# Two attention chunks of the next tile between the small layers of the third network, and a later cast

### What does this kernel compute?

```python
xn = layernorm(x)                                   # x: [8, 4096, 1024]
# attention branch: recurrence over time, dense layer, 5-tap convolution per feature
s_t = a*s_{t-1} + (1-a)*xn_t;   s = s @ W.T + b + depthwise_conv5(xn) + conv_b
# feed-forward branch: three cycles of one coupling net (1024->1024->512->256->1, Gelu, sigmoid)
gf = global_net(mean over time of xn)
out = xn
for _ in range(3):
    tf = coupling_net(out)
    out = out + (0.1 + r*(0.7*gf + 0.3*tf - 0.5)*2) * twist(out)   # twist swaps and signs quarters
y = x + s * silu(out)
```

### What was edited?

Chunks 0 and 1 of tile k+1 move from the start of iteration k+1 into iteration k: chunk 0 after layer 4 of the next first network, chunk 1 between layers 3 and 4 of the third network. Their PSUM bank is booked accordingly. The wait for the halo moves from before the eight state matmuls of chunk 0 to before its convolution. On ScalarE the cast of x for tile k+1 moves from before to after the Gelus of layer 2.

```diff
     for k in range(NT):
         if k > 0:
-            place(("a", k, 0), 0)
             place(("a", k, 1), 1)
...
             place(("l4", k + 1, 0), 6)
+            place(("a", k + 1, 0), 0)
         place(("l4", k, 2), 7)
...
                     evict(k, 1)
-                    if k + 1 < NT:
-                        cast_x(k + 1)
                 gelu2(k, 1, 0)
                 gelu2(k, 1, 1)
+                if 1 <= k < NT - 1:
+                    cast_x(k + 1)
                 gelu3(k, 1)
...
                 if e == 0:
                     pe.wait_ge(s_sv, k + 1)
-                    pe.wait_ge(s_halo, k + 1)
                 o = bank[:, (e % 2) * TT:(e % 2 + 1) * TT]
                 for c in range(NCH):
                     pe.matmul(out=o, lhsT=wtsb[:, c, e * P:(e + 1) * P], rhs=svb[:, c, :],
                               start=(c == 0), stop=False)
+                if e == 0:
+                    pe.wait_ge(s_halo, k + 1)
                 for t in range(5):
...
-                cut = [0, 4, 5, 6] if k + 1 < NT else [0, 4, 4, 4]
+                cut = [2, 4, 5, 6] if k + 1 < NT else [2, 4, 4, 4]
...
                 if k + 1 < NT:
                     layer4(k + 1, 0)
+                    attention(k + 1, 0)
                 layer3(k, 2)
+                if k + 1 < NT:
+                    attention(k + 1, 1)
                 layer4(k, 2)
```

### What did one profiled run look like?

One profiled execution on the slowest core, in us unless ns is written; L12 is line 12 of the kernel. 1 busy time (PEld: TensorE's weight loads), 2 busy tenths in 40 slices (PEclk: granted clock), 3 DMA queues, 4 the chain that ended last, 5 costly groups with the idle time before them and its releaser, 6 DMA issues.

```text
span 776.9 us, 16257 instructions; the slowest of 8 cores (770.1 to 776.9 us)
## 1 busy us (share of the span) xinstructions
PE 639.4 (82%) x5536; PEld 528.1 (68%) x5536; DVE 640.8 (82%) x996; ACT 541.0 (70%) x1084; POOL 69.4 (9%) x112
## 2 busy tenths in 40 slices
PE   0345575789899999999998999899989998999860
PEld 0133353578787878888787878787878787878640
DVE  1698564388979897989898989898989899988857
ACT  0015511487979796979697969796979697969662
POOL 5000000000101010101010100110010101010000
PEclk9968885799999999999999999999999999999985
DMA  8996992302352535363636362536354535440622
GB/s 145 316 268 205 291 215 69 55 16 66 65 163 63 163 68 164 62 169 64 169 56 173 60 176 56 157 75 163 68 138 95 151 82 130 103 109 2 164 54 109
DMA packets 28240, 95.50 MB, mean 123 GB/s; under 512 B 2304, under 2 KB 16640, under 8 KB 19200
## 3 DMA queue, kind: packets, MB, share of 16 engines
q0 software_dynamic: 4896, 35.13, 25.3%
q1 hardware_dynamic: 23264, 59.33, 22.7%
HBM read 67.68 MB, written 16.81 MB: 109 GB/s over the span
## 4 chain that ended last, share of the span: by engine, by line
PE 74%; DVE 9%; ACT 6%; issue 5%; DMA 5%; DVEq 0%; ACTq 0%; SPq 0%
PE pb L983 21%; PE pb L949 19%; PE pb L1017 15%; PE pb L1020 9%; PE pb L997 5%; DMA xr<-x_n 5%; DVE bnst L628 3%; PE pb L1005 2%; ACT h L477 2%; DVE scanb L706 1%; ACT h L483 1%; PE pb L929 1%; ACT h L470 1%; DVE wtsb L717 0%; ACT L435 0%
## 5 line engine op out<-in xcount | busy, mean ns | idle before, releaser
L983 PE MATMUL pb<-h,w2b 128*128 128x256 bf16 x1536 | 182.1, 277 | 8.4 <-ACT h L470 8.0
L983 PEld LDWEIGHTS pb<-h,w2b 128*128 128x128 bf16 x1536 | 151.6, 99 | 31.9 <-issue 12.2
L1017 PE MATMUL pb<-svb,wtsb 128*128 128x256 bf16 x1024 | 142.8, 286 | 1.1 <-issue 0.5
L1017 PEld LDWEIGHTS pb<-svb,wtsb 128*128 128x128 bf16 x1024 | 103.3, 102 | 21.6 <-issue 5.3
L470 ACT ACTIVATE h<-pre,svec_s 128x256 bf16<-128x256 f32 x256 | 110.1, 513 | 0.5 <-DVE pre L747 0.3
L1020 PE MATMUL pb<-xnb,diag 128*128 128x256 bf16 x640 | 96.3, 283 | 0.0
L477 ACT ACTIVATE h<-pb,svec_s 128x256 bf16<-128x256 f32 x192 | 83.5, 509 | 13.6 <-PE pb L983 11.8
L497 ACT ACTIVATE sret<-pb,bsum 128x256 f32<-128x256 f32 x128 | 53.1, 466 | 46.2 <-PE pb L1020 46.2
L706 DVE TENSOR_TENSOR_SCAN scanb<-a_s,carry,xn 128x256 f32<-128x256 f32 x128 | 83.8, 724 | 0.0
L1020 PEld LDWEIGHTS pb<-xnb,diag 128*128 128x128 bf16 x640 | 64.7, 101 | 10.4
L483 ACT ACTIVATE h<-pb,svec_s 128x256 bf16<-128x256 f32 x96 | 41.6, 500 | 41.0 <-PE pb L997 41.0
(11 more groups left out here) (123 smaller groups left out, 936.8 us busy)
## 6 DMA issues: line engine op xcount, KB each, us to landing
xr<-x_t POOLq DMA_DIRECT2D x15, 1024.0 KB, 8.3
y_t<-xr SPq DMA_DIRECT2D x15, 1024.0 KB, 3.8
xn<-MR SPq DMA_DIRECT2D x14, 1024.0 KB, 4.9
xn<-x_t POOLq DMA_DIRECT2D x14, 1024.0 KB, 8.1
xr<-x_n SPq DMA_DIRECT2D x7, 1024.0 KB, 21.3
sret<-w_ret_t SPq DMA_DIRECT2D x4, 1024.0 KB, 29.1
MR<-scr_stats SPq DMA_DIRECT2D x14, 256.0 KB, 3.9
xn<-x_t SPq DMA_DIRECT2D x3, 1024.0 KB, 23.7
```

The source lines that it names most:

```text
L983: i = pe.matmul(out=bank[:, m * TT:(m + 1) * TT], lhsT=w2b[:, cc, e * P:(e + 1) * P], rhs=h1[c == 0][:, cc, :], start=(cc == 0), stop=(cc ...
L1017: pe.matmul(out=o, lhsT=wtsb[:, c, e * P:(e + 1) * P], rhs=svb[:, c, :], start=(c == 0), stop=False)
```

### What were the times without the change?

| | |
|---|---|
| time, median of 3 (lowest to highest) | 776.28 us (775.99 to 776.66) |
| profiled execution, its own time | 778.61 us |
| its span on the slowest core (all cores) | 776.9 us (770.1 to 776.9) |
| busy: TensorE, VectorE, ScalarE, GpSimd | 639.4, 640.8, 541.0, 69.4 us |
| chain that ended last: TensorE, VectorE, ScalarE | 74%, 9%, 6% of the span |
| TensorE from 300 to 700 us, waits of layer 3 (L997) for Gelu of layer 2 | 11.1 us, 10 times, longest 1.1 |
| same stretch, waits of layer 4 (L1005) for Gelu of layer 3 | 7.2 us, 10 times, longest 0.7 |
| mean granted clock of the slowest core | 0.930 |

### What happened to the run time?

The edit saved 4.8% of the run time.

The kernel takes 739.6 us (739.14 to 740.14) where the kernel before took 776.47 us in the same runs: ratio 0.9522, interval 0.9506 to 0.9539, 4.8% faster. The profiled execution has a span of 738.5 us on its slowest core (733.4 to 738.5).

A forecast was written before the change was run, and what follows sets the result against it. TensorE bounds the kernel before, VectorE after: a tile falls from 39.3 to about 37.0 us, 2.3 us by 15 tiles, 35 us, less a little for the first and last tile, giving 742 us, range 735 to 756.

The forecast's parts named there:

- The gap and its price: TensorE after layer 4 of the next first network: 2.7 us per tile lost to waits, 1.7 us more in every other.
- about 36: TensorE's tile, with two of the four chunks put into the two waits, could shrink to about 36 us.
- The clock: First chunks behind TensorE's gap run at a lower granted clock, costing 1.7 us in every other tile.
- VectorE as the new bound: VectorE idles only 3.20 us of the 40.17 us tile, so its own loop needs about 37.0 us and becomes the bound.
- The stall in layer 2: Gelu of layer 1 starts about 0.4 us later, so TensorE stalls about half a microsecond in layer 2.
- The halo: Lands at 405.97; chunk 0 reaches its convolution at about 406.0, so its later wait is just met.
- The cast: Scan's cast on ScalarE, moved behind layer 2's Gelus, ends before VectorE wants it.
- The forecast's other side: VectorE delivers the halo late, TensorE stops twice, low clock in every tile: about 789 us; slower by over 0.2%, chance 0.04.
- The size: A tile takes about 37.0 instead of 39.3 us: 2.3 us by 15 tiles, 35 us.
- little: Deduction from the 35 us gain for the first and last tile, given no size of its own.

### Why was the prediction right?

The main cause: attention chunks of the next tile now fill the time in which TensorE stood still for ScalarE's Gelus in layers 3 and 4 of the third network. The tile shrank from 39.4 to 36.8 us, until VectorE, which no longer waits for another engine in the middle tiles, set it. The kernel went from 776.47 to 739.6 us, 37 us less; with the two other parts of the change (the later halo wait and the later cast) and no chunk moved it took 774.74 us.

- **The gap and its price.** The forecast read a gap after layer 4 of the first network: about 2.7 us lost to waits in each tile, and 1.7 us more in every other one, where the chunks behind the gap ran at a lower granted clock. Of the 36.82 us of a tile after, 0.50 + 0.57 us are waits counted from start to start (for the halo in chunk 0 and for the Gelus of layer 1 in layer 2; the timeline shows 0.34 and 0.41 us of idling, since a matmul's listed end overlaps the next where nothing waits). So TensorE's own work is 35.75 us, the "about 36" of the forecast. A tile of 38.50 us before held 2.75 us of standing still by that count, as forecast; the other, of 40.17 us, held 1.67 us of slow matmuls on top, 0.83 us on average. So the mean of the two, 39.33 us, lost 2.51 us: 1.68 us of waiting (2.75 less the new 1.07) and 0.83 us of clock, a third of the gain. No run gave the clock back with the waits left open, so this split rests on the tiles' lengths.
- **The clock.** The forecast counted it as returned once the gap is filled. The granted clock is 1.00, the higher of its two levels (2.4 GHz), in every stretch of 40 us from 200 to 680 us, where seven of the twelve had 0.96 before. The Trainium skill, "TensorE: Matmul & The Clock Gate", section "Seeing it yourself", says to budget 1.95 GHz, not 2.4, for sustained dense matmuls on all cores under the default power profile. These rows, taken on one core with all 8 at work, don't agree, and the measurement decides; under which power profile the chip ran is not on record.
- **VectorE as the new bound.** The forecast took a slow tile, 40.17 us, less VectorE's pause of 3.20 us in it, for VectorE's own loop: 37.0 us. Measured 36.81 us. That it is the bound is shown from both sides: 1.52 us more VectorE work per tile made the changed kernel 23.4 us slower (15 tiles of 1.52 are 22.8), and the kernel before did not move (777.52 us, ratio 0.9998). A quarter of that loop is four whole-tile multiplications in 32 bits, 2.29 us each in the trace. The Trainium skill, "VectorE: DVE Perf Modes", section "The TRN2 errata — SBUF-src ops pay a fixed extra latency per instruction", gives (N + 151) / 0.96 ns for an addition of two such tensors of N elements, 2291 ns for 2048; the trace agrees, with 2.29 us for the multiplication.
- **What was given back.** The stall in layer 2, about half a microsecond by forecast, is 0.41 us of idling, 0.57 us from start to start. The halo was forecast as just met by the eight matmuls ahead of its wait; TensorE idles 0.34 us for it. Of that, 0.14 us lie between the end of the copy (391.30) and the matmul (391.44), which the forecast put at nothing. The other 0.20 us are VectorE's: counted from the start of layer 4 of the first network, the copy ended 1.26 us later before (404.71 to 405.97) and 1.45 us later after (389.85 to 391.30). The sum saw VectorE become the bound, but took the halo's time from the trace in which VectorE still had a pause. This wait costs no time by itself: VectorE begins its second network 0.30 us after the tanh that it needs, where 0.11 us were enough while it waited for it, so TensorE has 0.19 us to spare. The halo's place does count: with the wait back in front of the eight matmuls (0.87 us) the kernel took 749.26 us, 9.7 us more, since that uses up what is to spare, VectorE pauses 0.54 us again, and the tile grows by 0.69 us.
- **The cast.** Forecast as ending before VectorE wants it, and it does: it ends at 404.30, VectorE begins the pair sum that reads it at 405.76 without a wait and goes straight on into the second network. With the cast back in its old place the kernel took 741.49 us and a middle tile 36.89 instead of 36.84 us. So of the three parts the chunks bring the time, the later halo wait keeps about 10 us of it, and the cast hardly matters.
- **One chunk or two.** The forecast did not split them. With chunk 0 alone moved the kernel took 746.31 us: 30 of the 37 us, and the clock stayed at 1.00 although a wait of 0.72 us per tile was open. The second chunk brought 0.38 us per tile, a third of the 1.13 us that the open wait cost: filling it opened the stall in layer 2 (0.57 us) and made the wait for the halo 0.19 us longer.
- **The forecast's other side**, a late halo that stops TensorE and a low clock in every tile (789 us), did not come: the halo was late, but by 0.34 us, and from 200 to 680 us no stretch had a granted clock under 1.00.
- **The size.** 2.3 us by 15 tiles was forecast; 13 tiles in the middle took 39.38 us each before and 36.84 us after, 2.54 us less. 15 times that is 38 us and the kernel gained 37, so outside them about 1 us was given back, the "little" of the forecast. The 2.4 us between 742 and 739.6 us are close to the 0.16 us by which VectorE's loop was read too long (36.97 against 36.81 us), 15 times.

### What carries over to other kernels?

When the bound engine has gaps, price the filling by the loop of the second-busiest engine: its period less its longest wait (here 40.17 - 3.20 us) told the new tile within 0.2 us, where the gap itself promised more. A wait at the head of a group of instructions, for something that only the later ones read, belongs in front of those: it was worth 10 us here once the slack was gone. To show that an engine is the bound, give it a measured bit more work in both kernels: the one that it bounds grows by all of it, the other not at all, as long as the bit fits into the engine's pauses (here 1.52 us into pauses of 1.5 to 3.2 us). And count a wait of TensorE from start to start: the bracket of 0.34 us stood for 0.50 us.

### What had not been expected of the hardware

The sum of its waits alone did not bring TensorE's clock down. The changed kernel with 1.52 us of extra VectorE work waits more than the kernel before (TensorE's waits from 180 to 700 us add up to 27.8 against 24.1 us), but in four places of the tile (one more wait of 0.2 us is not shown), and its granted clock is 1.00 in every stretch from 200 to 680 us:

```profile
PE pb L1024 <- POOL xnb L390: 8.6, 13, 0.7
PE pb L952 <- ACT sret L497: 8.1, 14, 0.6
PE pb L986 <- DVE Vs L697: 5.6, 13, 0.8
PE pb L986 <- ACT h L470: 5.3, 13, 0.4
```

In the kernel before its waits stand close together, those of 1.11 and 0.72 us within 3 us with the last six matmuls of layer 3 between, and behind them the clock fell in about every other tile. One such wait left open, 0.72 us with only chunk 0 moved, did not lower it, nor did one of 1.02 us with the halo wait put back. What the difference rests on, the runs do not tell.
